# Chunked linear attention: the state product in four 32-row output bands, one 32-column block per head pair

**Profiler page.** One profiled execution on the slowest core, in us unless ns is written; L12 is line 12 of the kernel. 1 busy time (PEld: TensorE's weight loads), 2 busy tenths in 40 slices (PEclk: granted clock), 3 DMA queues, 4 the chain that ended last, 5 costly groups with the idle time before them and its releaser, 6 DMA issues.

```text
span 236.4 us, 5209 instructions
## 1 busy us (share of the span) xinstructions
PE 213.7 (90%) x1616; PEld 159.7 (68%) x1616; DVE 149.3 (63%) x578; ACT 130.9 (55%) x395; POOL 92.7 (39%) x120
## 2 busy tenths in 40 slices
PE   2969999999999999998883995999999999997993
PEld 1847878788978888787762882555555655585772
DVE  0138485787978788789866531455555655524894
ACT  2475769596869878795446111355555655522221
POOL 8100002504627072644667770154564545530000
PEclk9999999999999999999977697799999999999999
DMA  5999999999994726210693005259999993229991
GB/s 167 347 365 240 247 153 332 421 415 402 324 391 184 252 95 234 109 71 26 204 403 111 11 1 148 65 151 340 393 395 383 401 384 125 69 81 359 426 378 68
DMA packets 22904, 57.15 MB, mean 242 GB/s; under 512 B 3557, under 2 KB 13531, under 8 KB 22754
## 3 DMA queue, kind: packets, MB, share of 16 engines
q1 hardware_dynamic: 17922, 41.89, 53.8%
q0 software_dynamic: 4960, 14.99, 16.5%
HBM read 36.35 MB, written 22.76 MB: 250 GB/s over the span
## 4 chain that ended last, share of the span: by engine, by line
PE 60%; DMA 16%; DVE 7%; ACT 5%; issue 4%; POOL 4%; SPq 2%; POOLq 0%; DVEq 0%; ACTq 0%
PE VO L447 16%; PE QK L447 11%; PE PX L447 7%; PE tB L447 6%; DMA choice_rows<-soft,dest 6%; DMA w_r<-choice_rows 6%; PE SC L447 5%; POOL slot_rows L416 4%; PE X L447 3%; PE tA L447 3%; PE tA L687 2%; DMA slot_rows<-rows,slot_u 2%; PE tB L687 2%; PE SC L693 2%; SPq L366 1%
## 5 line engine op out<-in xcount | busy, mean ns | idle before, releaser
L416 POOL DMA_INDIRECT slot_rows<-rows,slot_u x48 | 48.1, 1003 | 41.8 <-ACT rows L734 27.1
L438 POOL DMA_INDIRECT choice_rows<-soft,dest x32 | 31.1, 973 | 37.1 <-DVE dest L1181 21.6
L447 PEld LDWEIGHTS QK<-xT,w_r 128*128 128x128 f32 x128 | 16.8, 207 | 0.8 <-issue 0.4
L447 PE MATMUL QK<-xT,w_r 128*128 128x128 f32 x128 | 17.2, 292 | 0.0
L447 PE MATMUL SC<-w_r,Kbd 128*128 128x256 f32 x64 | 15.3, 381 | 2.0 <-ACT w_r L734 1.4
L447 PE MATMUL VO<-w_r 128*64 128x32 f32 x256 | 14.8, 224 | 0.0
L447 PEld LDWEIGHTS SC<-w_r,Kbd 128*128 128x128 f32 x64 | 12.0, 190 | 4.0 <-issue 2.5
L447 PEld LDWEIGHTS VO<-w_r 128*64 128x64 f32 x256 | 13.9, 138 | 1.2 <-issue 0.3
L447 PE MATMUL QK<-w_r,Sst 128*64 128x192 f32 x128 | 14.6, 351 | 0.0
L447 PE MATMUL VO<-w_r,Sst 128*64 128x192 f32 x128 | 14.6, 351 | 0.0
L966 DVE COPY_PREDICATED w_r<-cst,SC 128x1024 f32<-128x1024 int32 x8 | 10.4, 1304 | 6.4 <-PE SC L447 6.3
(11 more groups left out here) (161 smaller groups left out, 528.6 us busy)
## 6 DMA issues: line engine op xcount, KB each, us to landing
w_r<-in_experts SPq DMA_DIRECT2D x32, 640.0 KB, 7.0
w_r<-choice_rows SPq DMA_DIRECT2D x8, 768.0 KB, 9.7
slot_rows<-filler SPq DMA_DIRECT2D x1, 4384.0 KB, 29.8
late<-slot_rows SPq DMA_DIRECT2D x32, 137.0 KB, 4.6
choice_rows<-zeros POOLq DMA_DIRECT2D x4, 768.0 KB, 9.8
choice_rows<-zeros POOLq DMA_DIRECT2D x2, 1536.0 KB, 11.0
late<-in_x SPq DMA_DIRECT2D x1, 1024.0 KB, 8.7
result<-Sst SPq DMA_DIRECT2D x8, 128.0 KB, 2.9
```

The lines of the kernel that those rows point to most:

```text
L416: pool.indirect_dma_start(slots, bass.IndirectOffsetOnAxis(ap=slot_u[par][:, k:k + 1], axis=0), rows[par][:, :], None, bounds_check=last_slot,
L438: pool.indirect_dma_start(parts, bass.IndirectOffsetOnAxis(ap=dest[q][:, :], axis=0), eo[q][:, :], None, bounds_check=last_part, oob_is_er ...
L447: return pe.matmul(o, a, b, start=start, stop=stop, skip_group_check=True)
```

**Starting point.**

| what | before |
| --- | --- |
| median of 3 runs | 237.81 us (237.69 to 239.26) |
| the profiled execution: its own time | 238.33 us |
| its span | 236.4 us |
| TensorE matmuls busy | 213.7 us (90%) |
| weight loads busy (they overlap matmuls) | 159.7 us (68%) |
| VectorE busy | 149.3 us (63%) |
| ScalarE busy | 130.9 us (55%) |
| GpSimd busy | 92.7 us (39%) |
| chain that ended last: TensorE's share | 60% |
| chain that ended last: DMA's share | 16% |

**Computes.**

```python
def step(S, inp):
    Q, K, V, G = inp
    Gbase = G[:, :, 0]
    qg = Q * scale * jnp.exp(G)
    o_inter = jnp.einsum('bhld,bhdv->bhlv', qg, S)
    Qh = Q * jnp.exp(G - Gbase[:, :, None]) * scale
    Kh = K * jnp.exp(Gbase[:, :, None] - G)
    A = jnp.einsum('bhld,bhsd->bhls', Qh, Kh)
    A = jnp.where(tril, A, 0.0)
    o_intra = jnp.einsum('bhls,bhsv->bhlv', A, V)
    glast = G[:, :, -1]
    Ks = K * jnp.exp(glast[:, :, None] - G)
    S_new = S * jnp.exp(glast)[..., None] + jnp.einsum('bhld,bhlv->bhdv', Ks, V)
    return (S_new, o_inter + o_intra)
```

**Patch.** 32-column blocks in four bands.

Each group's state product of 128x128 for two chunks is replaced by four products of 32 key columns (two heads) with the same 32 value columns of both chunks; band `j` writes output rows 32j to 32j+31, and the result takes 2 groups x 2 chunks x 32 columns of `PX`. The carried state keeps 32 columns for each group. `queried_state` spreads it over the four blocks of a group and masks it while it writes the full `Tst`; `closing_state` multiplies the compact state by its decay and adds the product, in one operation for each group, and no longer reads `Tst`. GpSimd's wait before it overwrites the decay coefficients follows their last reader.

```diff
-        Umid = sb("Umid", [P, KC, P])
+        Umid = sb("Umid", [P, KC, 2 * D])
...
+        PXs = PX[:, 0:KC * 2 * 2 * D].rearrange("p (g c n) -> p g c n", g=KC, c=2)
...
             def coefficients(m, par):
                 pool.wait_ge(s["ab"], m + 1)
                 if alive(m - 2, NT):
-                    pool.wait_ge(s["T1"], m - 1)
+                    pool.wait_ge(s["U"], 2 * m - 2)
...
             def state(m, par):
...
                 for g in range(KC):
-                    last = mm(PX[:, g * HID:(g + 1) * HID].rearrange("p (c n) -> p c n", c=2), Kt[:, g * P:(g + 1) * P],
-                              Vz[par][:, :, g * P:(g + 1) * P], True)
+                    for j in range(4):
+                        pair = slice(g * P + 32 * j, g * P + 32 * j + 32)
+                        last = mm(PXs[32 * j:32 * j + 32, g, :, :], Kt[:, pair], Vz[par][:, :, pair], True)
                 last.then_inc(s["Pp"], 1)
...
+            def state_at(slot):
+                return Sst[:, slot, 0:KC * 2 * D].rearrange("p (g n) -> p g n", g=KC)
+
             def queried_state(m, par, c):
-                slot = m + m // TPB
-                src = Umid[:, :, :] if c else Sst[:, bass.ds(slot, 1), :].rearrange("p a (g n) -> p (a g) n", g=KC)
+                src = Umid[:, :, :] if c else state_at(m + m // TPB)
...
                 for g in range(KC):
-                    last = dve.scalar_tensor_tensor(Tst[c][:, g, :], src[:, g, :], fc[par][:, c, g:g + 1], blk,
-                                                    ALU.mult, ALU.mult)
+                    last = dve.scalar_tensor_tensor(Tst[c][:, g, :].rearrange("p (j n) -> p j n", n=2 * D),
+                                                    src[:, g, :].unsqueeze(1).to_broadcast([P, 4, 2 * D]), fc[par][:, c, g:g + 1],
+                                                    blk.rearrange("p (j n) -> p j n", n=2 * D), ALU.mult, ALU.mult)
                 last.then_inc(s[f"T{c}"], 1)
 
             def closing_state(m, par, c):
-                slot = m + m // TPB + 1
-                dst = Sst[:, bass.ds(slot, 1), :].rearrange("p a (g n) -> p (a g) n", g=KC) if c else Umid[:, :, :]
+                src = Umid[:, :, :] if c else state_at(m + m // TPB)
+                dst = state_at(m + m // TPB + 1) if c else Umid[:, :, :]
                 dve.wait_ge(s[f"T{c}"], m + 1)
                 dve.wait_ge(s["Pp"], m + 1)
-                dve.tensor_tensor(dst, PX[:, :].rearrange("p (g c n) -> p g c n", g=KC, c=2)[:, :, c, :],
-                                  Tst[c][:, :, :], ALU.add).then_inc(s["U"], 1)
+                for g in range(KC):
+                    last = dve.scalar_tensor_tensor(dst[:, g, :], src[:, g, :], fc[par][:, c, g:g + 1], PXs[:, g, c, :],
+                                                    ALU.mult, ALU.add)
+                last.then_inc(s["U"], 1)
```

**Effect.** Run time went down by 0.94%.

| what | before | after |
| --- | --- | --- |
| median of 20 runs each | 238.71 us (237.01 to 241.64) | 237.21 us (234.43 to 239.25) |
| ratio to before | 1 | 0.9906, 95% interval 0.988 to 0.9932 |
| the profiled execution: its own time, its span | 238.33 us, 236.4 us | 236.81 us, 235.0 us |
| start of the first transpose of the experts in the profiled execution | 145.12 us | 142.32 us |

A forecast was written before the change was run, and what follows sets the result against it. The prediction took the chain of waits through TensorE in eight attention tiles as the bound. Eight times 0.36 us is 2.9 us, of which about 2.4 us was counted on: 235.4 us, range 233.8 to 238.3 us.

The forecast's parts named there:

- The state product stands on the end-setting chain in every tile: Eight attention tiles: waits run almost unbroken through TensorE, the product taking 0.99 us in each, so savings count eight times.
- Sixteen passes cost 0.63 us, 39 ns each: State product on TensorE: sixteen overlapping 64-column passes replace four of 256 columns, 0.36 us less a tile.
- the values' two halves: Values' sixteen passes alternate between upper and lower 64 output rows: 90 to 98 ns each, against 191 ns estimated for one alone.
- 78 ns for a pass that runs alone: State product: estimated cost of one 64-column pass without overlap.
- 0.88 ns a column: Column part of the pass estimate, from 135 ns for 128 columns and 248 ns for 256.
- the 22 ns that it added to each pass: Fixed part of the pass estimate, from the same 128- and 256-column passes.
- Without overlap the product would take 1.25 us: Rival for the state product: sixteen passes at 78 ns, 0.26 us more a tile, kernel near 239.9 us; no separate chance given.
- Attend's 58 ns a pass: Rival mark from attend's 32-column passes: state product 0.93 us, next to no gain; no separate chance given.
- About 0.5 us of 2.9 us is lost: Eight tiles save 2.9 us; about 2.4 us counted on, for imperfect pairing and loss where tiles hand over to the experts.
- VectorE's closing steps: VectorE's closing additions of 422 ns become two operations near 200 ns or less each; little gain, off the chain.

**Why the prediction was nearly right in time and wrong in two of its steps.**

The main cause of the measured 0.9% (ratio 0.9906): the state product on TensorE's chain fell from 0.99 to 0.36 us in each of eight tiles, 5.0 us, and about 1.9 us of that was given back where the third tile's decay coefficients `fc` wait behind GpSimd's zero-fill of `choice_rows`, which itself waits for a 4.4 MB transfer. With the zero-fill issued one tile step later, behind those coefficients, the changed kernel measured 0.975 of the kernel before (0.9635 to 0.9864), and the kernel before with the same move 0.997 (0.992 to 1.0021).

- *The state product stands on the end-setting chain in every tile, so what it saves comes off.* Right: the period of the steady tiles fell from 13.33 to 12.72 us, by the 0.6 us that the product lost.
- *Sixteen passes cost 0.63 us, 39 ns each, since bands overlap as the values' two halves do.* The direction was right, the size off: 0.36 us. The step took 78 ns for a pass that runs alone and halved it for pairs. With all passes in one band the block took 1.01 us, with two bands 0.57, with four 0.36: 55 ns a pass in a band, and four bands at once, not two. 64 columns at the prediction's 0.88 ns a column are 56 ns, the measured distance of two passes of one band; the 22 ns that it added to each pass do not show there. The Trainium skill, TensorEngine Tiling (Array Packing), section Theoretical Speedup, gives up to four times where the small dimension is at most 32. The runs agree for the passes, which from one band to four shrink from 0.88 to 0.23 us behind a fixed 0.13 us; the whole block gained 2.8 times (1.01 to 0.36 us).
- *Without overlap the product would take 1.25 us, and the kernel would end near 239.9 us.* The price of this rival was too high for the same reason: the measured 1.01 us in one band is the old 0.99 us.
- *Attend's 58 ns a pass may be a floor for any short pass.* It is not: sixteen passes in 0.36 us are 23 ns each.
- *About 0.5 us of 2.9 us is lost, where the tiles hand over to the experts.* This step failed in place and size. The loss was about 1.9 us of 5.0, in the third tile, on an engine that the prediction did not look at. The wait was in sight before the change: VectorE's first `Tst` of that tile already sat 0.25 us for `fc`, and GpSimd's zero-fill ended 0.2 us after TensorE had begun the tile's state product. Any gain of the first tiles had to run into it.
- *VectorE's closing steps gain little and lie off the chain.* Right, though the operations took about 240 ns each and not 200 or less: two of them stand for one of 422. The banded products alone, with VectorE's old work and the zero-fill moved, measured 0.9863 (0.9778 to 0.9949).

The two misses have opposite signs, 2.1 us more saved (0.27 us a tile) and about 1.4 us more lost in the third tile, and cancel for the most part. That the forecast saving of 2.4 us lay near the measured 2.2 us is luck to that extent. The largest chance, 0.46, stood on a gain of over 1%; the measured 0.9% falls to the one beside it, within 1% (0.44).

What became of the lead behind the attention stays open in the main. In the profiled executions of the two kernels and of five variants, 60.5 to 63.6 us lie between the first transpose of the experts and the products behind their last pair, without order by kernel. The shortest is the one whose TensorE waited least for the first rows of the experts (0.93 us, the others 1.34 to 2.50), and the only one whose granted clock stayed full in the 4 us behind that wait (1.00, the others 0.50 to 0.68); no run varied that wait alone. The moved zero-fill's lead of 4.75 us at the start of the experts was 3.7 us at the end.

**What to carry to other kernels.**

When a chain is shortened step by step, list the events beside it that do not move with it, such as a queue that waits for a fixed transfer, and compare their times with the chain's: the gain made ahead of such an event is worth only the slack that it has. A wait of a few tenths of a microsecond in the profile before is the place to look. For small f32 products like these, count the passes of the busiest band of output rows, not all passes: sixteen, eight and four of them took 1.01, 0.57 and 0.36 us.

**What the runs showed of the hardware that was not expected.**

Four bands of 32 output rows, all with the full 128 rows of input, ran side by side in f32, weight loads included: sixteen loads and sixteen passes in 0.36 us. Within a band the passes started 56 ns apart, across bands 7 ns. The order, round the bands or band by band, changed the block by 0.02 us.

A wait of 1.70 to 1.71 us on TensorE in the attention was followed by about half the granted clock in two of four profiled executions and by the full clock in the other two. In the changed kernel's profiled execution the clock stayed full and the waits alone cost 1.9 us; with the products issued band by band it fell to 0.50, and the scores of that tile took 3.06 us on the chain instead of 1.73. A wait of 1.38 us ahead of the last stage was followed by a lower clock in five of eleven.
